# 22 dummy products of the identity on TensorE in the first ten microseconds of a gated cross-attention block

## The edit

A new helper issues products of the f32 identity with itself into a bank that nothing reads before it is written again. It is called with 14 ahead of `first_rows` and with 8 ahead of the turn of the query weight's bound. It waits only for the identity.

```diff
+            def warm_first(n):
+                pe.wait_ge(ident_ready, 1)
+                for _ in range(n):
+                    nc.tensor.matmul(mix_ps[:, 0:P], ident[:, :], ident[:, :], start=True, stop=True)
+
             def warm(n, t=0):
...
+            warm_first(14)
             first_rows()
             spread_context(0, up_b)
+            warm_first(8)
             spread_weight(0, up_b)
             first_query()
             spread_weight(1, up_b)
```

## The program it belongs to

```python
def linear(x, w, b): return jnp.einsum('blc,oc->blo', x, w) + b
def rms_norm(x, w):  return x * jax.lax.rsqrt(jnp.mean(x * x, -1, keepdims=True) + 1e-6) * w
...
q = rms_norm(linear(layernorm(x), q_w, q_b), norm_q_w).reshape(B, L, 16, 32)
k = rms_norm(linear(ctx, k_img_w, k_img_b), norm_k_img_w).reshape(B, L, 16, 32)
v = linear(ctx, v_img_w, v_img_b).reshape(B, L, 16, 32)
out = linear(softmax(q k^T / sqrt(32)) v, o_w, o_b)
x = x + tanh(g_xattn) * out
h = square(relu(layernorm(x) @ ternary(W_fc).T))
x = x + tanh(g_ffn) * (rms(h) @ ternary(W_proj).T)
```

## Where the time went without the edit

| | |
|---|---|
| time, median of 3 runs | 923.18 us (922.71 to 924.92) |
| the profiled execution's own time | 922.2 us |
| its span | 920.4 us |
| mean granted TensorE clock | 0.985 |
| TensorE busy | 873.2 us, 95% |
| ScalarE busy | 801.4 us, 87% |
| VectorE busy | 709.5 us, 77% |
| GpSimd busy | 559.8 us, 61% |

### Profiler output for the unedited kernel

One profiled execution on the slowest core, in us unless ns is written; L12 is line 12 of the kernel. 1 busy time (PEld: TensorE's weight loads), 2 busy tenths in 40 slices (PEclk: granted clock), 3 DMA queues, 4 the chain that ended last, 5 costly groups with the idle time before them and its releaser, 6 DMA issues.

```text
span 920.4 us, 22304 instructions
## 1 busy us (share of the span) xinstructions
PE 873.2 (95%) x7493; PEld 526.6 (57%) x7589; DVE 709.5 (77%) x1546; ACT 801.4 (87%) x1608; POOL 559.8 (61%) x616
## 2 busy tenths in 40 slices
PE   6687789999999999999999999999999999999998
PEld 3243455556556666555566665556566655666675
DVE  6989999988788787878788787878878787876301
ACT  5988999898998888899998888998988889889674
POOL 2312346777667666667677666666776666756476
PEclk9887999999999999999999999999999999999999
DMA  8849676577657766666577656676767556764401
GB/s 346 213 105 206 139 164 110 104 140 128 126 117 127 136 113 101 123 127 128 118 132 126 120 102 122 122 131 116 134 126 123 120 105 124 129 102 84 81 13 47
DMA packets 319890, 115.78 MB, mean 126 GB/s; under 512 B 305184, under 2 KB 305440, under 8 KB 318240
## 3 DMA queue, kind: packets, MB, share of 16 engines
q1 hardware_dynamic: 319776, 114.34, 63.3%
HBM read 30.67 MB, written 8.39 MB: 42 GB/s over the span
## 4 chain that ended last, share of the span: by engine, by line
PE 79%; ACT 3%; issue 2%; POOL 1%; DVE 1%; POOLq 0%; ACTq 0%; DVEq 0%
PE mix_pair L594 12%; PE up_pair L578 11%; PE up_pair L579 11%; PE mix_pair L593 9%; PE score_pair L533 5%; PE score_pair L532 5%; PE score_pair L531 5%; PE mix_pair L531 3%; PE score_ps L533 3%; PE mix_pair L532 3%; PE mix_pair L533 3%; PE score_ps L532 3%; PE score_ps L531 3%; PE score_pair L662 2%; PE score_pair L594 1%
## 5 line engine op out<-in xcount | busy, mean ns | idle before, releaser
L578 PE MATMUL up_pair<-ft_all,w 128*128 128x256 f16 x960 | 214.4, 272 | 1.9 <-DMA ft_all<-x_rows 0.9
L579 PE MATMUL up_pair<-ft_all,w 128*128 128x256 f16 x960 | 214.4, 272 | 0.0
L2178 POOL TENSOR_TENSOR big<-h_all,big 128x512 f16<-128x512 f32 x128 | 154.0, 1203 | 56.8 <-ACT h_all L1026 38.0
L594 PE MATMUL mix_pair<-w,big 128*128 128x512 bf16 x464 | 175.9, 379 | 7.0 <-issue 4.1
L2188 POOL TENSOR_TENSOR h_all<-h_all,hh_sb 128x512 f32<-128x512 f32 x112 | 142.8, 1275 | 27.9 <-ACT hh_sb L1044 26.4
L593 PE MATMUL mix_pair<-w,big 128*128 128x512 bf16 x383 | 145.2, 379 | 0.3 <-POOL big L2178 0.2
L2133 POOL TENSOR_TENSOR ln_rstd<-ln_in,minus_half 128x1 f32<-128x1 f32 x64 | 45.4, 710 | 112.0 <-issue 90.7
L578 PEld LDWEIGHTS up_pair<-ft_all,w 128*128 128x128 bf16 x960 | 93.7, 98 | 18.0 <-ACT h_all L1017 1.1
L579 PEld LDWEIGHTS up_pair<-ft_all,w 128*128 128x128 bf16 x960 | 93.8, 98 | 15.5
L1086 ACT ACTIVATE score_ps<-score_ps,exp_bias,exp_scale 128x128 f32<-128x128 f32 x256 | 94.9, 443 | 0.0
L1086 ACT ACTIVATE score_pair<-score_pair,exp_bias,exp_scale 128x128 f32<-128x128 f32 x256 | 94.1, 431 | 0.1
(11 more groups left out here) (234 smaller groups left out, 2296.0 us busy)
## 6 DMA issues: line engine op xcount, KB each, us to landing
x_sb<-in_x SPq DMA_DIRECT2D x32, 256.0 KB, 3.5
ctx_sb<-in_ctx_t SPq DMA_DIRECT2D x32, 256.0 KB, 3.6
out<-out_sb SPq DMA_DIRECT2D x31, 256.0 KB, 3.4
big<-in_w_proj_t SPq DMA_DIRECT2D x4, 1024.0 KB, 6.0
big<-in_w_fc_t SPq DMA_DIRECT2D x2, 1024.0 KB, 6.8
pt<-p_rows SPq DMA_TRANSPOSE x128, 3.2
big<-in_wq_t SPq DMA_DIRECT2D x1, 1024.0 KB, 4.9
big<-in_wk_t SPq DMA_DIRECT2D x1, 1024.0 KB, 7.5
```

Of the source, the lines that this page charges most:

```text
L578: nc.tensor.matmul(dst[:, half], w, ft[i][:, c, :], start=(c == 0), stop=False)
L579: last = nc.tensor.matmul(dst[:, half], w, ft[i][:, C + c, :], start=False, stop=(c == C - 1))
L594: last = nc.tensor.matmul(dst[:, cols], ht_lo[i][:, row], w2[:, m, cols], start=False, stop=(m == M - 1))
L2178: nc.gpsimd.tensor_tensor(ht_lo[i][:, rows], h_sb[k % 3][:, :], ht_hi[i][:, rows], ALU.subtract).then_inc(hlo_ready, 1)
```

## Timing with the edit

Change in run time: -0.28%.

| | before | with the 22 dummies |
|---|---|---|
| time, median | 922.74 us (922.12 to 924.92, 6 runs) | 919.91 us (918.79 to 921.20, 6 runs) |
| the profiled execution's own time | 922.2 us | 920.16 us |
| its span | 920.4 us | 918.3 us |

The ratio is 0.9972, 95% interval 0.9960 to 0.9984: 2.8 us faster, with 1.5 to 3.7 us inside the interval.

A forecast was written before the change was run, and what follows sets the result against it. In the first 17 us TensorE was taken to be slow, not short of work. A 2.3 us shorter query product and earlier turns bring first scores some 1.9 us earlier, carried to the end: 921.3 us, range 918.9 to 923.8.

The forecast's parts named there:

- The main cause: First query product: slow because TensorE idled until 10 us; dummies make it 2.3 us shorter, releasing the key bound's turn.
- the early lead: Start of the kernel: VectorE regains its 1.82 us of idling, first scores come some 1.9 us earlier.
- ScalarE's limit: Value weight lands at 14.50 us; its 1.9 us pass precedes ScalarE's second key weight pass, which moves only 1.2 us.
- the length of the dummies: Ahead of tile 0's rows, the 14 end between 6 and 7.5 us; the 8 take 1.8 us at full clock.
- the feared other side: Clock not kept up: 14 end at 7.5 us, 8 take 3.4 us, query bound 1 us late; about 924.2 us.
- a us either way: Behind the start, the earlier start carries to the end, give or take a us from later clock changes.

## Afterwards

### Why the prediction was right, and which of its terms were mis-sized

The forecast was 921.3 us with a range of 918.9 to 923.8 us, most likely within 0.3% of before; measured were 919.9 us, ratio 0.9972 (0.9960 to 0.9984), and in a second series 921.75 us, 0.9987 (0.9975 to 1.0000).

**The main cause held.** The first query product ran at half clock for most of its length, because TensorE had hardly worked before 10 us, and the turn of the key weight's bound waits for its end. With the dummies the product takes 3.60 us instead of 5.86 and the turn comes at 13.4 us instead of 16.55; VectorE's waits for the query and the key bound fall from 3.2 to 0.4 us, and tile 0's key rows are sent off 2.75 us sooner. That start is what the kernel gains from. With the 22 dummies kept and that turn, with all of TensorE's work behind it, held back by 12 more, the key rows left 0.5 us later than before and the gain was gone: 924.3 us, 1.0020 (1.0009 to 1.0031) of before. Of the ten profiled executions of changed kernels, the six in which tile 0's key rows left over 2 us sooner took 919.3 to 922.6 us, the other four 923.4 to 924.4 us. How much of the early lead reaches the end is less sure, as told below.

**Mis-sized: the early lead.** The prediction said that VectorE regains the 1.82 us for which it waited for the key bound and that the first scores come 1.9 us earlier. It counted one of two waits. VectorE had also waited 1.38 us for the query bound's turn. The turns of tile 0's rows and of that bound, put at some 0.4 us each, gained 0.46 and 0.31 us, as forecast; but they stand ahead of everything and so add to the 1.82 us. Another 0.15 us is luck: the rows were ready that much sooner in this execution. In the second profiled execution with all 22 the clock rose later, the query bound turned 0.2 us later than before, and the lead was 2.0 us, near the forecast.

**Right, but without weight: ScalarE's limit.** The value weight still landed at 14.5 us and ScalarE's second pass over the key weight moved by 1.2 us, as forecast. VectorE's next steps did not stand behind it: the raw query rows came 2.8 us sooner.

**Right: the length of the dummies,** between 6 and 7.5 us for the end of the 14, and 1.8 us for the 8. They ended at 6.3 us and, in the second execution, at 7.4 us; the 8 took 2.0 us. In the second case the rows' turn was 0.9 us behind its rows: a piece of the feared other side, in which the dummies end late and something waits for them, in a kernel that still gained.

**Too narrow: "a us either way" behind the start.** In the six executions with the 14 or all 22 and a full-clock query product, leads of 2.0 to 2.75 us at tile 0 became 1.2 to 5.0 us in the steady part. A part of the spread arises near 50 us: from tile 0's to tile 1's attention rows the lead grew by 1.7 to 2.8 us where tile 1's value product ran at full clock, and by 0.8 to 1.0 us where it began at half. But up to tile 7 the lead then fell by 0.0 to 1.8 us in either group, and what decides that is not shown: it was 3.2 us in two executions with the half clock and 1.6 us in one with the full clock. With 15 dummies put near 50 us and none at the start the lead grew by 3.2 us within a tile, but the product started 0.9 us later behind them and the time was 922.6 us, as before. At the end the lead fell by another 1.6 to 2.1 us in all seven executions with the 14 or the 22 alone. TensorE waited there 1.1 to 1.3 us for the last tile's transposed probabilities, of which one took 4.5 to 6.0 us from issue to landing; in the profiled execution of before none took over 3.9 us and TensorE did not wait. The 2.8 us measured are the start's 2.0 to 2.75 us with a scatter of about its size on top, and that the two nearly agree is partly luck: the second series gave a ratio of 0.9987, a gain of 1.2 us, and no gain at all lies at the edge of its interval.

**Not asked: what each group of dummies does.** The 8 alone gave nothing, 922.2 us: the clock then rises while the query bound waits for them. The 14 alone gave nothing either in the time, 923.3 and 923.0 us, though four of their five profiled executions had the 3.60 us product. In the fifth the clock had risen late, fell again in the 2.5 us for which TensorE then stood idle, and the product took 4.85 us. In two executions with the 8 as well in which the clock rose as late, the idle stretch was 0.7 us and the product took 3.60 us. That the 8 guard against this is the likeliest reason why only all 22 gain. An estimate of its size: the late rise came in three of the eight executions with the 14, and the fifth execution took 3.4 us more than the average of the other four, which makes 1.3 us on average, about the 1.0 us between the two kernels in the series that had both. Why the 14 alone gain nothing at all over the kernel before is not explained by that, and stays open.

### What to carry to other kernels

Look in the first microseconds for a product that takes much longer than its like a little later; if what follows waits for its end, dummy products in the idle time ahead of it can give the difference back. Place them so that they end before the real operands arrive (the 8 alone did not, and gained nothing) and so that no long idle stretch follows, in which the clock can fall again, as it did in one execution of the 14 alone. Count every wait that the earlier end shortens, not only the longest. And judge a gain of a few microseconds by series of runs: the steady lead in two traces of one kernel differed by 2.6 us.

### What the runs showed of the hardware

- The granted clock was printed as 1.00 for 10 to 15 us of the kernel before, while its query product took 5.86 us against 3.60 us for the same product behind it. Durations showed the half clock there, the column did not.
- When the clock rises differs from execution to execution: the same 14 products, from the same 1.52 us on, took 4.74 to 6.06 us. The Trainium skill, "TensorE: Matmul & The Clock Gate", Part 1, says that the number of slow products at the start varies from run to run; the traces here agree, with those 1.3 us.
- In one kernel, the one with the 14 alone, the clock outlasted 1.9 to 2.1 us of idling behind one small product four times and was lost in 2.47 us once. The longer idle stretch went with the late rise: the 14 took 5.80 us, tile 0's rows turned 0.5 us later than in three of the other executions (7.16 us), and the query bound with them, while the small product in between was at most 0.1 us later.
- The last tile's four transposes of probabilities took at most 3.9 to 4.0 us from issue to landing in three of the eleven profiled executions, and TensorE did not wait for them. In the other eight one took 4.5 to 6.0 us, and TensorE waited 1.1 to 1.5 us. What makes a transpose land late stays open.
